# Decoder layer on one core: decay products of 128 columns per batch, the keys' step products on ScalarE, key sums one step later

## The diff under test

TensorE makes 128 sums per batch, not 448. They are counted from the middle of each block as before, but the column of a block's middle token, where the sum would be zero, holds the sum from the middle of the block before it to this one. Four batches fit in the bank, so all eight products of a group stand together at the turn. ScalarE takes three exponentials of them: `dq` for queries, `step` (the three middle columns), and `dk` with the sign turned, for keys. VectorE sets the middle columns to one and multiplies the keys by `dk`, each block for itself. For every batch ScalarE then makes the keys of block i out of those of block i-1, times `step`, three operations in a row. The sum of the key's exponentials and its reciprocal move from step w = 0 to w = 1, the keys' normalisation from w = 1 to w = 2, and the second load of a k/v weight is split one step earlier. The diff, without new semaphores and tile declarations:

```diff
+MID = [BLK * i + BLK // 2 - 1 for i in range(NB)]
-    ab = c[:, K_AB:K_AB + P + LT]
-    ab[:, 0:P] = (upto - upto[:, mid]) / GATE_NORM
-    for i in range(NB):
-        m = BLK * i + BLK // 2 - 1
-        ab[:, P + LO[i]:P + LO[i] + LW[i]] = (upto[:, m:m + 1] - upto[:, 0:LW[i]]) / GATE_NORM
+    ab = c[:, K_AB:K_AB + P]
+    ab[:, :] = (upto - upto[:, mid]) / GATE_NORM
+    for i in range(1, NB):
+        ab[:, MID[i]] = (upto[:, MID[i]] - upto[:, MID[i - 1]]) / GATE_NORM
...
-            units.append(("kv", k + 2, 0, 8 * k + 7))
-            units.append(("kv", k + 2, 1, 8 * k + 8))
+            units += [("kv", k + 2, 0, 8 * k + 7), ("kv", k + 2, 1, 8 * k + 7)]
...
-        def decays(m, y):
-            if y == 0:
-                pe.wait_ge(glo_ok, m + 1)
-                pe.wait_ge(ksT_ok, m + 1)
-            else:
-                pe.wait_ge(dec_ok, HALF * m + y)
-            if m == 0 and y == 0:
+        def decays(m):
+            pe.wait_ge(glo_ok, m + 1)
+            pe.wait_ge(ksT_ok, m + 1)
+            if m == 0:
                 pe.wait_ge(ab_ok, 1)
-            pe.matmul(Kp[:, 0:P + LT], g_hi[:, y, :], ab[:, :], start=True, stop=False)
-            pe.matmul(Kp[:, 0:P + LT], g_lo[:, y, :], ab[:, :], start=False, stop=True).then_inc(dec_ps, 1)
+            for y in range(HALF):
+                pe.matmul(Kp[:, y * P:(y + 1) * P], g_hi[:, y, :], ab[:, :], start=True, stop=False)
+                mm = pe.matmul(Kp[:, y * P:(y + 1) * P], g_lo[:, y, :], ab[:, :], start=False, stop=True)
+            mm.then_inc(dec_ps, 1)
...
         def linear_scores(n):
-            if n % HALF == 0:
-                pe.wait_ge(kd_ok, n // HALF + 1)
+            pe.wait_ge(kd_ok, n + 1)
...
-            if w == 0 and m_dec is not None:
-                decays(m_dec, 1)
...
-            if w == 0 and m_dec is not None:
-                decays(m_dec, 2)
...
-            if w == 0 and m_dec is not None:
-                decays(m_dec, 3)
...
             if w == 3 and m_turn is not None:
-                decays(m_turn, 0)
+                decays(m_turn)
...
-        def exp_dec(m, y):
-            act.wait_ge(dec_ps, HALF * m + y + 1)
+        def exp_dec(m):
+            turned = Kp[:, :].rearrange("p (y s) -> p y s", y=HALF)
+            of = HALF * (m % 2)
+            act.wait_ge(dec_ps, m + 1)
             if m >= 2:
-                act.wait_ge(l_ps, HALF * (m - 1))
-            act.activation(dec[:, HALF * (m % 2) + y, :], Kp[:, 0:P + LT], ACT.Exp).then_inc(dec_ok, 1)
+                act.wait_ge(qdT_ok, HALF * (m - 1))
+            act.activation(dq[:, of:of + HALF, :], turned, ACT.Exp).then_inc(dq_ok, 1)
+            if m >= 2:
+                act.wait_ge(kd_ok, HALF * (m - 1))
+            act.activation(step[:, of:of + HALF, :], turned[:, :, MID[1]::BLK], ACT.Exp).then_inc(step_ok, 1)
+            if m:
+                act.wait_ge(kd_own, m)
+            act.activation(dk[:, :, :], turned, ACT.Exp, scale=-1.0).then_inc(dk_ok, 1)
+
+        def step_keys(n):
+            b = n % B
+            if n % HALF == 0:
+                act.wait_ge(step_ok, n // HALF + 1)
+                act.wait_ge(kd_own, n // HALF + 1)
+            if n >= B:
+                act.wait_ge(l_ps, n - B + 1)
+            for i in range(1, NB):
+                if i > 1:
+                    act.wait_ge(kd_steps, 2 * n + i - 1)
+                act.activation(kd[:, b, LO[i]:LO[i] + BLK * i], kd[:, b, LO[i - 1]:LO[i]], ACT.Copy,
+                               scale=step[:, b, i - 1:i]).then_inc(kd_steps if i < NB - 1 else kd_ok, 1)
...
             if steps(n, 1):
                 copy_qrT(n - 1)
+                step_keys(n - 1)
...
         def decay_k(m):
-            dve.wait_ge(dec_ok, HALF * m + HALF)
+            of = HALF * (m % 2)
+            mids = slice(MID[1], P, BLK)
+            dve.wait_ge(dq_ok, m + 1)
+            dve.memset(dq[:, of:of + HALF, mids], 1.0).then_inc(ones_in, 1)
+            dve.wait_ge(dk_ok, m + 1)
+            dve.memset(dk[:, :, mids], 1.0).then_inc(ones_in, 1)
+            dve.wait_ge(ones_in, 2 * m + 2)
             dve.wait_ge(ksT_ok, m + 1)
-            of = HALF * (m % 2)
+            if m >= 2:
+                dve.wait_ge(l_ps, HALF * (m - 1))
             for i in range(NB):
-                to = dec[:, of:of + HALF, P + LO[i]:P + LO[i] + LW[i]]
-                op = dve.tensor_tensor(to, ksT[:, :, 0:LW[i]], to, ALU.mult)
-            op.then_inc(kd_ok, 1)
+                at_i = LO[i] + BLK * i
+                op = dve.tensor_tensor(kd[:, of:of + HALF, at_i:at_i + BLK], ksT[:, :, BLK * i:BLK * (i + 1)],
+                                       dk[:, :, BLK * i:BLK * (i + 1)], ALU.mult)
+            op.then_inc(kd_own, 1)
...
                 m = quad(n, 0)
                 if m is not None:
                     decay_k(m)
-                m = quad(n, 4)
-                if m is not None and m >= 1:
-                    sum_k(m)
             if w == 1:
                 m = quad(n, 3)
                 if m is not None and m >= 1:
+                    sum_k(m)
                     gate_k(m)
...
-            if w == 1:
-                m = quad(n, 3)
+            if w == 2:
+                m = quad(n, 2)
                 if m is not None and m >= 1:
                     normalise_k(m)
```

More of the change, by code:

```diff
@@ L46 @@
 K_AB = K_ML + HID
-K_ALL = K_AB + P + LT
+K_ALL = K_AB + P
+MID = [BLK * i + BLK // 2 - 1 for i in range(NB)]
 def constants():
@@ L163, in program @@
     xs = sb("xs", [P, B, HID])
-    dec = sb("dec", [P, B, P + LT])
+    dq = sb("dq", [P, B, P])
+    kd = sb("kd", [P, B, LT])
     krT = sb("krT", [P, B, WIN + P])
@@ L186, in program @@
     cst = sb("cst", [P, K_AB])
-    ab = sb("ab", [P, P + LT], F32R)
+    ab = sb("ab", [P, P], F32R)
+    dk = sb("dk", [P, HALF, P])
+    step = sb("step", [P, B, NB - 1])
     cs = sb("cs", [P, R_ALL])
@@ L322, in program @@
     dec_ps = sem("dec_ps")
-    dec_ok = sem("dec_ok")
+    dq_ok = sem("dq_ok")
+    dk_ok = sem("dk_ok")
+    step_ok = sem("step_ok")
+    ones_in = sem("ones_in")
+    kd_own = sem("kd_own")
+    kd_steps = sem("kd_steps")
     kd_ok = sem("kd_ok")
@@ L463, in _ @@
         sp.dma_start(cst[:, K_COS:K_AB], consts[:, K_COS:K_AB]).then_inc(consts_in, 16)
-        sp.dma_start(dec[:, B - 1, :], consts[:, K_AB:K_ALL]).then_inc(sums_in, 16)
+        sp.dma_start(kd[:, B - 1, 0:P], consts[:, K_AB:K_ALL]).then_inc(sums_in, 16)
         load(4)
@@ L497, in project_kv @@
                 if pair == 0 and m >= 2:
-                    pe.wait_ge(dec_ok, HALF * (m - 1))
+                    pe.wait_ge(dk_ok, m - 1)
                 if pair == 1 or m == 1:
@@ L585, in linear_scores @@
             for i in range(NB):
-                mm = pe.matmul(Lp[:, i * P:(i + 1) * P], dec[:, b, P + LO[i]:P + LO[i] + P], qdT[:, i, :],
+                mm = pe.matmul(Lp[:, i * P:(i + 1) * P], kd[:, b, LO[i]:LO[i] + P], qdT[:, i, :],
                                start=True, stop=True)
@@ L657, in _ @@
             w = n % HALF
-            m_kv, m_turn, m_dec = quad(n, 8 - w), quad(n, 1), quad(n, 0)
+            m_kv, m_turn = quad(n, 8 - w), quad(n, 1)
             if m_kv is not None and m_kv < 2:
@@ L766, in tokens @@
             else:
-                pe.wait_ge(dec_ok, N)
+                pe.wait_ge(dk_ok, NQ)
             for c in range(C):
@@ L916, in gate_hi @@
             if m:
-                act.wait_ge(dec_ps, HALF * m)
+                act.wait_ge(dec_ps, m)
             act.activation(g_hi[:, :, :], gate[:, :, :], ACT.Copy).then_inc(ghi_ok, 1)
@@ L930, in copy_ksT @@
             if m:
-                act.wait_ge(kd_ok, m)
+                act.wait_ge(kd_own, m)
             act.activation(ksT[:, :, :], Kp[:, :].rearrange("p (y s) -> p y s", y=HALF), ACT.Copy).then_inc(ksT_ok, 1)
-        def exp_dec(m, y):
-            act.wait_ge(dec_ps, HALF * m + y + 1)
+        def exp_dec(m):
+            turned = Kp[:, :].rearrange("p (y s) -> p y s", y=HALF)
+            of = HALF * (m % 2)
+            act.wait_ge(dec_ps, m + 1)
             if m >= 2:
-                act.wait_ge(l_ps, HALF * (m - 1))
-            act.activation(dec[:, HALF * (m % 2) + y, :], Kp[:, 0:P + LT], ACT.Exp).then_inc(dec_ok, 1)
+                act.wait_ge(qdT_ok, HALF * (m - 1))
[4 more added lines that the diff above has]
+            if m:
+                act.wait_ge(kd_own, m)
+            act.activation(dk[:, :, :], turned, ACT.Exp, scale=-1.0).then_inc(dk_ok, 1)
[11 more added lines that the diff above has]
+                               scale=step[:, b, i - 1:i]).then_inc(kd_steps if i < NB - 1 else kd_ok, 1)
         def copy_q(n):
@@ L1007, in _ @@
         act.wait_ge(sums_in, 16)
-        act.activation(ab[:, :], dec[:, B - 1, :], ACT.Copy).then_inc(ab_ok, 1)
+        act.activation(ab[:, :], kd[:, B - 1, 0:P], ACT.Copy).then_inc(ab_ok, 1)
         copy_kv(1, 1)
@@ L1021, in _ @@
                 copy_q(n)
-            if w == 0 and m_dec is not None:
```

(13 more changed lines are left out.)

## The computation

```python
H, KVH, D, W = 32, 8, 128, 64                 # 32 query heads, 8 key heads
qs  = softmax(q);  ks_ = softmax(k)           # over the 128 features
gs  = log_sigmoid(k) / 16                     # the gate of every token and feature
def step(S, x):                               # linear attention, token by token
    q_t, k_t, v_t, g_t = x
    S = S * exp(g_t)[..., None] + k_t[..., None] * v_t[..., None, :]
    return S, einsum('bhk,bhkv->bhv', q_t, S)
o_ = 0.5 * sliding_window_attn(rope(q), rope(k), v) + 0.5 * o_lin
```

## Where the time went without the edit

| | |
|---|---|
| time, median of 3 runs | 903.79 us (902.84 to 904.35) |
| the profiled execution | 902.41 us, span 900.2 us |
| granted TensorE clock, mean | 0.985 |
| busy: TensorE, its weight loads | 843.4 us (94%), 690.0 us (77%) |
| busy: VectorE, ScalarE, GpSimd | 670.5, 500.2, 543.0 us |
| chain that ended last | TensorE 81%, VectorE 9%, issue 4%, GpSimd 3%, ScalarE 2% |
| decay products, L533 and L534 | 64 each, mean 487 and 371 ns |
| their exponentials, L938 (448 columns) | 64, mean 535 ns |
| a ScalarE copy of 256 columns, L890 | 32, mean 368 ns |

### One profiled run, no edit

The page is one execution under the profiler, slowest core; times in us unless marked ns, Lnnn a source line. Parts: engine busy times, 40 slices in busy tenths (PEclk is TensorE's granted clock), DMA queues, the critical chain, the costliest instruction groups (busy, mean ns, idle before and its releaser), DMA issues.

```text
span 900.2 us, 15351 instructions
## 1 busy us (share of the span) xinstructions
PE 843.4 (94%) x4956; PEld 690.0 (77%) x4956; DVE 670.5 (74%) x1328; ACT 500.2 (56%) x1324; POOL 543.0 (60%) x544
## 2 busy tenths in 40 slices
PE   4799999999999999999999999999999967889986
PEld 3688888888888888888888888888888743555554
DVE  7646877678777868686878677767788769888963
ACT  2645566666565656575656656665656425444431
POOL 0456776767675767585867667676776617343320
PEclk9899999999999999999999999999999999999999
DMA  8501011001100110101010111100000000000000
GB/s 252 146 24 47 14 48 47 25 24 36 37 24 24 36 40 21 48 25 36 12 48 24 36 30 43 36 24 25 24 28 21 0 1 1 1 25 12 13 24 23
DMA packets 26782, 31.67 MB, mean 35 GB/s; under 512 B 2624, under 2 KB 15168, under 8 KB 26704
## 3 DMA queue, kind: packets, MB, share of 16 engines
q1 hardware_dynamic: 26704, 30.70, 11.3%
HBM read 28.59 MB, written 2.10 MB: 34 GB/s over the span
## 4 chain that ended last, share of the span: by engine, by line
PE 81%; DVE 9%; issue 4%; POOL 3%; ACT 2%; DMA 0%; SPq 0%; POOLq 0%; DVEq 0%; ACTq 0%
PE bank L546 6%; PE bank L544 6%; PE bank L545 6%; PE bank L611 6%; PE bank L612 6%; PE bank L601 6%; PE bank L586 6%; PE bank L574 6%; PE bank L505 4%; PE bank L507 3%; PE bank L506 3%; PE bank L555 3%; PE bank L563 3%; PE bank L595 3%; PE bank L533 2%
## 5 line engine op out<-in xcount | busy, mean ns | idle before, releaser
L1582 POOL TENSOR_TENSOR qr<-qs,cst 128x512 f32<-128x512 f32 x64 | 83.1, 1298 | 152.8 <-ACT qs L945 152.8
L544 PE MATMUL bank<-wq_hi,hT_hi 128*128 128x512 f32 x256 | 110.5, 431 | 0.0
L953 ACT ACTIVATE eq<-qs,qmx 128x128 f32<-128x128 f32 x256 | 99.7, 399 | 14.0 <-DVE qmx L1259 14.0
L945 ACT ACTIVATE qs<-bank 128x512 f32<-128x512 f32 x64 | 38.2, 598 | 123.1 <-PE bank L546 123.1
L611 PE MATMUL bank<-wo_hi,oF 128*128 128x512 f32 x256 | 104.6, 409 | 1.3 <-ACT oF L978 1.3
L546 PE MATMUL bank<-wq_hi,hT_lo 128*128 128x512 f32 x256 | 101.8, 398 | 0.0
L1259 DVE TENSOR_REDUCE qmx<-qs 128x4 f32<-128x512 f32 x64 | 43.8, 685 | 77.8 <-ACT qs L945 77.7
L612 PE MATMUL bank<-wo_lo,oF 128*128 128x512 f32 x256 | 101.5, 397 | 0.0
L545 PE MATMUL bank<-wq_lo,hT_hi 128*128 128x512 f32 x256 | 100.9, 394 | 0.0
L505 PE MATMUL bank<-wkv_hi,hT_hi 128*128 128x256 f32 x256 | 87.4, 341 | 7.3 <-DVE wkv_lo L1217 2.8
L1575 POOL TENSOR_TENSOR qswap<-qs,cst 128x256 f32<-128x256 f32 x128 | 91.7, 739 | 0.0
(11 more groups left out here) (187 smaller groups left out, 2361.0 us busy)
## 6 DMA issues: line engine op xcount, KB each, us to landing
raw<-in_Wq SPq DMA_DIRECT2D x32, 256.0 KB, 2.8
raw<-in_Wo SPq DMA_DIRECT2D x32, 256.0 KB, 2.6
xs<-in_x SPq DMA_DIRECT2D x8, 256.0 KB, 4.5
raw<-in_Wk SPq DMA_DIRECT2D x16, 128.0 KB, 2.3
raw<-in_Wv SPq DMA_DIRECT2D x16, 128.0 KB, 2.8
ctx_sb<-in_ctxT SPq DMA_DIRECT2D x4, 512.0 KB, 7.0
out_x<-fin SPq DMA_DIRECT2D x8, 256.0 KB, 2.0
raw<-in_AT SPq DMA_DIRECT2D x4, 256.0 KB, 2.6
```

Source lines behind the costliest of these rows:

```text
L544: pe.matmul(Qp[:, :], hi[c], wq_hi[k % 2][:, c, :], start=(c == 0), stop=False)
L953: op = act.activation(eq[:, g, :], qs[:, g, :], ACT.Exp, bias=qmx[:, g:g + 1], accum_out=qsm[:, g:g + 1])
```

## A guess before measuring

TensorE was taken to bound the 64-step loop; of 1.1 us freed a group, some 0.7 went to eq and 0.1 to 0.8 to other delays, little returned, about 0.2 kept: 3 us. Predicted 900.5 us, range 889 to 912.

## On the chip

The kernel now needs 1.2% more time.

The changed kernel takes 914.29 us (913.63 to 914.95, 4 runs) against 904.07 us: a ratio of 1.0124, 95% interval 1.0103 to 1.0145 (ratios here are those on record; the quotient of two medians, 1.0113 for this pair, differs a little). It is slower by 10 us, and TensorE does less work in it.

What follows compares the result with a forecast made beforehand.

Steps and rivals of the forecast that it cites:

- the price of the late v: Copy of v queued behind the gate, itself behind key sum (0.67 us) and reciprocal (0.18): part of another 0.1 to 0.8 us a group.
- What is freed: TensorE's decay products: about 2.0 us a group becomes 0.9 us, freeing 1.1 us a group, 17 us over 16 groups.
- The wait for eq: Step after the turn, transpose of eq: 1.0 us freed there against 0.3 us slack, so some 0.7 us becomes a wait.
- three scalings a batch: ScalarE's dependent scalings, 0.7 us a step; with three exponentials at the turn, which may hold up the copy of q.
- strongest way to the other side: Delayed copies of q and v both stall TensorE, 0.5 us a group beyond what is freed: 912 us; slower given 0.31.

## Review

### Why the prediction was wrong

It forecast a small gain, 900.5 us, and the kernel takes 914.3 us, above the whole range.

**The main cause.** The change moves the sum of the key's exponentials and its reciprocal on VectorE from one step to the next, and there puts them ahead of the gate. VectorE works in order, so the gate came 0.80 us later (taken from TensorE's projection of q in that step); ScalarE, which keeps a place for the gate's copy ahead of the copies of k and v, made v 0.79 us later; and TensorE, which may not project the next keys before v has left the PSUM bank, began that projection 0.8 us later in every group of four steps that has a next projection. With these two calls exchanged, gate first, the changed kernel took 903.9 us and the wait for v was gone from the loop; with this move alone and the old decays, the kernel took 914.4 us. The order that the move brings is the loss, and the rest of the change, the fewer decay columns with the wait that they expose, comes out even. The k/v weight that is split one step earlier was not timed alone; that stands in the kernel that took 903.9 us too.

**The step that failed.** It is the price of the late v. The prediction followed this very path, the sum of 0.67 us and the reciprocal of 0.18 us ahead of the gate, and the copy of v that ended just as TensorE came to reuse the bank. It then priced it at "0.1 to 0.8 us a group", as if some groups had room, and its forecast, 0.2 us kept of 1.1 freed with 0.7 going to eq, has room for no more than about 0.2. The groups had no room: before, v ended 0.05 us ahead of its use, and measured were 0.80 us in the groups that begin a key head and 0.79 us in those that end one, in 13 of the 14 groups counted (the last projects no keys). A path whose last result arrives as it is needed passes on what is put into it; the low end of that term had no row behind it.

**What is freed.** The prediction took 1.1 us a group off TensorE. The products of 128 columns follow each other at 0.11 us, as it said, but the last pair of the old ones stood in a gap of 0.4 us that TensorE has behind the mix, ahead of the linear scores, anyway: that step takes 0.89 us in both kernels where no decay products stand in it. Freed were 0.84 us.

**The wait for eq.** The prediction said that GpSimd's chain from the copied q to eq, the normalised exponentials of q, would end after TensorE, freed of two pairs of products, came to transpose it, at a price of 0.7 us a group. That held: the stall there measured 0.5 to 0.7 us. It was made by the freed time: with GpSimd's order exchanged (eq first, then the rotated keys) the old kernel did not move (903.5 us), the changed one lost the wait and 7.9 us of its loop (909.1 us; the rest went to stretches of lower granted clock, mostly behind the loop).

**ScalarE.** The prediction feared that its new work, three scalings a batch that make one block's keys out of the last one's, would hold up the copy of q; it did not. In three steps of four the copy starts 1.67 us after TensorE's second half of the projection of q, as before. In the step of the late v it starts at 2.46 us, behind the copy of v; with the gate first it is back at 1.68 us, the scalings still in. The three scalings took 1.05 us a batch by their rows, not 0.7:

```profile
L957 ACT ACTIVATE kd<-kd,step 128x96 f32<-128x96 f32 x64 | 24.1, 376 | 2.1
L957 ACT ACTIVATE kd<-kd,step 128x64 f32<-128x64 f32 x64 | 22.3, 348 | 2.1
L957 ACT ACTIVATE kd<-kd,step 128x32 f32<-128x32 f32 x64 | 21.0, 328 | 0.0
```

The 32, 64 and 96 columns differ by some 0.02 us; the rest, by an estimate from these three rows, is a fixed cost of about 0.3 us each. The Trainium skill, "ScalarE: Activation LUTs", section "What ACT_TABLE_LOAD costs", gives 186 ns and 0.833 ns a column, and about 93 ns more for a scale that is read from memory. By an estimate from these figures the three take 306 to 359 ns, and the trace agrees within 22 ns (328 to 376 ns). Without the scalings the loop was 0.32 us a group shorter, so they are a part of the loss, but a small one.

**The sum.** In the groups that end a key head: 0.84 us freed; 0.79 us paid for v, 0.58 for eq (its late start and a slower first transpose), 0.14 for the decays that wait behind the linear scores, some 0.06 in other places: 0.73 us a group slower. In those that begin one eq takes 0.79 us, and the group is 1.11 us slower. The prediction's strongest way to the other side, late copies of q and v and 912 us, is close to what came in its number, but only half of its cause is there: v stalled TensorE, q did not.

**What the change could have given.** With both exchanges, gate ahead of key sum and eq ahead of rotated keys, the changed kernel took 893.8 us, 1% under the kernel before (0.9902, 0.9871 to 0.9933), and no third wait took the place of the two. The decay products were worth their freed time; the change spent it twice in the order of other engines' queues.

### What to carry to other kernels

Where an engine is busy all the time and works in order, look for each result that it takes at the distance from "ready" to "used": a path that ends just as its result is needed, as v did here with 0.05 us to spare, has no slack, and what is put ahead of it in another engine's queue is paid nearly in full (0.85 us of work on VectorE, 0.8 us of stall), though VectorE was busy for only 74% of the time. Work taken off the busy engine shortens these distances too, as it did for eq, so the queues of the others have to be put in the new order of need: what the busy engine waits for first, what is needed a step later behind it. And when several moves come as one change, time them apart: here one exchange of two lines in the order of VectorE decided between no gain and 10 us of loss, and one more on GpSimd turned it into a gain of 10 us.

### What the runs showed of the hardware

TensorE has a gap of 0.4 us between the mix and the linear scores that the profile puts down to "issue" (72 idle times of 0.24 us of the weight loads after the change, two at each place), even when every operand had long been ready (in one step of the kernel after the keys were there at 400.2 us and the queries at 400.5, and the products started at 402.1). It comes with the mix and not with the linear scores: where the projection of keys follows the mix, its second product starts 0.53 us after its first, against 0.21 us in the half that does not (405.37 and 405.90, 400.67 and 400.88 us in the kernel before). What makes it was not tried.

Behind the loop, where TensorE waits for other engines, the granted clock falls for short stretches, and how many of them an execution meets differs: from the last transpose of qr to the end, the profiles of kernels that differ only in the loop took from 183.4 to 188.4 us. That is half of the effect studied here, so a difference between two single spans does not show what a change in the loop is worth.
